# Exchanging the PSUM banks, and the waits in front of them, of the second and third value product of each graph in a four-layer graph network

**Profiler page.** The page is one execution under the profiler, slowest core; times in us unless marked ns, Lnnn a source line. Parts: engine busy times, 40 slices in busy tenths (PEclk is TensorE's granted clock), DMA queues, the critical chain, the costliest instruction groups (busy, mean ns, idle before and its releaser), DMA issues. The chain is left out here.

```text
span 2154.8 us, 34486 instructions
## 1 busy us (share of the span) xinstructions
PE 2077.1 (96%) x12526; PEld 1758.3 (82%) x12526; DVE 1617.7 (75%) x4801; ACT 1503.3 (70%) x2984; POOL 772.6 (36%) x888
## 2 busy tenths in 40 slices
PE   6899999999999999999999999999999999999987
PEld 6778797887978878797887978878797887979865
DVE  6687887868778677887868778687887868778653
ACT  6677594967849577594967849577694967859532
POOL 2433334243423424344243423434333343423411
PEclk9999999999999999999999999999999999999999
DMA  3101000010100101001010100101000010100100
GB/s 126 45 21 45 25 14 32 25 45 25 45 25 1 45 25 45 25 6 40 26 45 25 45 25 1 45 25 45 25 30 22 20 45 25 45 6 1 45 6 5
DMA packets 47306, 65.61 MB, mean 30 GB/s; under 512 B 3744, under 2 KB 21536, under 8 KB 47008
## 3 DMA queue, kind: packets, MB, share of 16 engines
q1 hardware_dynamic: 47136, 63.42, 8.9%
HBM read 59.22 MB, written 4.19 MB: 29 GB/s over the span
## 5 line engine op out<-in xcount | busy, mean ns | idle before, releaser
L642 PE MATMUL banks<-F,PT 128*128 128x128 f32 x4096 | 543.8, 276 | 3.1 <-ACT PT L936 2.4
L642 PEld LDWEIGHTS banks<-F,PT 128*128 128x128 f32 x4096 | 509.0, 192 | 18.8 <-DVE PT L1238 4.7
L443 POOL TENSOR_SCALAR U<-U,rden 128x512 f32<-128x512 f32 x192 | 132.5, 698 | 297.2 <-DVE rden L1230 297.2
L1238 DVE COPY PT<-banks 128x512 f32<-128x512 f32 x256 | 175.2, 684 | 77.6 <-PE banks L636 75.3
L971 ACT ACTIVATE F<-banks,dcols 128x512 f32<-128x512 f32 x288 | 195.7, 686 | 49.5 <-PE banks L510 45.6
L936 ACT ACTIVATE PT<-banks 128x512 f32<-128x512 f32 x256 | 151.2, 591 | 85.4 <-PE banks L636 85.4
L443 POOL TENSOR_SCALAR tiles<-tiles,rden 128x512 f32<-128x512 f32 x192 | 137.5, 727 | 134.8 <-DVE rden L1230 134.6
L476 POOL TENSOR_TENSOR HS<-HT,HS 128x512 fp32r<-128x512 f32 x64 | 83.5, 1304 | 240.1 <-ACT HS L1000 240.1
L443 POOL TENSOR_SCALAR adjT<-adjT,rden 128x512 f32<-128x512 f32 x128 | 88.6, 696 | 194.6 <-DVE rden L1230 194.5
L506 PE MATMUL banks<-HS,WH 128*128 128x512 f32 (+1 forms) x368 | 153.0, 416 | 1.5 <-ACT HS L899 1.4
L413 POOL TENSOR_TENSOR rstd<-var,mhalf 128x4 f32<-128x4 f32 x64 | 67.0, 1047 | 240.4 <-DVE var L1138 240.4
(11 more groups left out here) (221 smaller groups left out, 5352.0 us busy)
## 6 DMA issues: line engine op xcount, KB each, us to landing
adjN<-in_adj_dram SPq DMA_DIRECT2D x32, 1024.0 KB, 5.6
adjT<-in_adjt_dram SPq DMA_DIRECT2D x16, 1024.0 KB, 5.5
xin<-in_x_dram SPq DMA_DIRECT2D x18, 256.0 KB, 2.8
out_dram<-X SPq DMA_DIRECT2D x16, 256.0 KB, 5.9
F<-in_wraw_dram SPq DMA_DIRECT2D x1, 1076.0 KB, 9.7
adjT<-in_c2w_dram SPq DMA_DIRECT2D x1, 1024.0 KB, 11.7
PT<-in_fcw_dram SPq DMA_DIRECT2D x1, 512.0 KB, 5.7
PT<-in_fpw_dram SPq DMA_DIRECT2D x1, 512.0 KB, 7.1
```

Of the source, the lines that this page charges most:

```text
L443: pool.tensor_scalar(SC[s][h % RING][:, t, 0:NODES], SC[s][h % RING][:, t, 0:NODES], rden[s][:, h % RING, t:t + 1], 1.0, ALU.mult, ALU.mul ...
L642: last = pe.matmul(B[s][:, 3, part(j)], PT[s][:, k, part(j)], G[s][:, k, h * DIM:(h + 1) * DIM], start=(h == 0 and j == 0 and k == 0), sto ...
L1238: dve.tensor_copy(PT[s][:, j, :], pt_bank(s, j)).then_inc(S["pt_dve"], 1)
```

**Timings so far.**

- median of 3 runs: 2161.02 us (2158.74 to 2164.31)
- profiled execution: 2156.58 us, span 2154.8 us
- TensorE matmul, busy: 2077.1 us (96%)
- TensorE weight load, busy: 1758.3 us (82%)
- VectorE, busy: 1617.7 us (75%)
- ScalarE, busy: 1503.3 us (70%)
- GpSimd, busy: 772.6 us (36%)
- mean granted TensorE clock: 0.994 of full

**Task.**

```
x: (16, 512, 128)   adj: (16, 512, 512)
h = relu(layernorm(x)); x = x + L0(h, adj)   # attention with 8 heads, output projection, sigmoid
h = relu(layernorm(x)); x = x + L1(h, adj)   # masked bilinear attention with a gate
h = relu(layernorm(x)); x = x + L2(h, adj)   # 5 rounds of message passing through a GRU cell
h = relu(layernorm(x)); x = x + L3(h)        # convolution, distance kernel, one GRU cell

L0: feat_proj = h @ fc_w + fc_b, in 8 heads
    q, k = feat_proj @ q_w, feat_proj @ k_w
    attn = softmax(leaky_relu(q + k^T + (1 - adj) * -1e9))
    out  = sigmoid((attn @ feat_proj over the heads) @ fp_w + fp_b + h)
```

**Modification.** The second and the third value product of each graph exchange banks, and with them the waits: product 1 now waits for `kq_rows` and goes into bank 3, product 2 waits for `residual` of graph g-2 and goes into bank 1. From then on bank 1 and bank 3 stay exchanged in the rotation up to product 7. The 16 matmuls of `busy` stay ahead of product 1, and the number and the order of the instructions on all engines stay as they are.

```
@@ -297,7 +297,7 @@
         def value_bank(i):
-            return (2, 1, 3)[i % 3]
+            return (2, 3, 1)[i % 3]
@@ -593,13 +593,13 @@
                     yield
                     if i == 0 and g >= SLOTS:
                         pe.wait_ge(*after("h_new", (g - SLOTS) * (LAYERS2 + 1) + LAYERS2))
-                    if i == 1 and g >= 1:
-                        busy(B[s][:, 0, :], 16)
-                    if i == 1 and g >= SLOTS:
+                    if i == 2 and g >= SLOTS:
                         pe.wait_ge(*own("residual", g - SLOTS, 3))
                     if i == 0 and g == 0:
                         pe.wait_ge(m_low, 1)
-                    if i == 2:
+                    if i == 1:
+                        if g >= 1:
+                            busy(B[s][:, 0, :], 16)
                         pe.wait_ge(*after("kq_rows", g))
                     if i >= 3:
                         pe.wait_ge(*after("g_act" if half else "g_dve", g, (i - 3) // 2 + 1))
```

**Predicted.** VectorE, not TensorE, was taken to bound this stretch. Gains of 0.7 (earlier start), 4.2 (half clock) and 1.4 (graph 6) sum to 6.3 us, from 2156.58 to 2150.3, also for the median; range 2147.0 to 2159.0.

**After the run.** New time over old: 0.995, so faster.

The changed kernel takes 2149.73 us, the median of 4 runs (2148.91 to 2153.45), against 2162.61 us (2158.74 to 2164.31) of the kernel before in the same comparison: a ratio of 0.995 with a 95% interval of 0.9932 to 0.9969. The forecast was 2150.3. The profiled execution of the changed kernel took 2148.91 us, 7.67 less than that of before.

The account below looks back on a forecast made before the run.

Parts of the forecast that it names:

- What bounds: From the key rows to the softmax VectorE, busy 3.37 of 3.40 us, sets the pace; TensorE waits in its chain.
- Product 1 and what is queued behind it: Product 1 starts 0.59 us earlier, idle shrinks from 1.67 to 1.08, and product 2's wait for the residual costs nothing.
- What is late next: Transposes L563 wait for VectorE's normalized tiles, so 0.59 shrinks to 0.07 us in each of ten graphs, together 0.7.
- The half clock: Behind product 1 of graphs 2, 3 and 13 the clock no longer falls: 3 x 1.41 = 4.2 us gained.
- The sentence on the Trainium skill: The skill warns only of longer idle gaps; by it, shortening the gap at three half-clock stretches returns nothing: 2154.3 us.
- Graph 6: The residual comes last here; product 1 and L614 go ahead, product 2 waits for it, and 1.39 us is saved.
- the 2.48 of the upper bound: Gain in us at graph 6 if the clock stays full, with L744 at 768.52 instead of 771.00.
- Graphs 0 and 1: Graph 0: no cost. Graph 1: idle grows from 1.22 to 1.91 us; clock cost 0 or 1.41, taken as 0.
- The sum: Over the whole kernel 0.7 + 4.2 + 1.4 = 6.3 us gained, taking the profiled 2156.58 to 2150.3.
- The median: Stood 4.44 us above the profiled execution, read as some three more half-clock stretches that also go; forecast 2150.3.
- a fixed difference: Alternative reading of the 4.44 us between median and profiled execution: it stays, giving 2154.7; chance 0.06.
- the 5 that were named as a sign of the contrary: Timed runs of the changed kernel still spreading over 5 us would show the forecast wrong.

Follow-up runs that it names:

- the last four kernels: Changed kernel with graph 6's residual first (2146.83 us), with the adjacency step behind the tiles (2146.68), with both (2145.45), with both and low rows earlier (2143.57).

**Why the prediction was right.**

*What bounds.* Right: VectorE bounds this stretch, and TensorE's wait stands in its chain. VectorE takes 4.27 for its stretch instead of 4.29.

*Product 1 and what is queued behind it.* Right: idle 1.04 to 1.07 where 1.08 was worked out, product 2 without a wait at all graphs but 6, and 16.8 us of waits for the key rows where 17 were expected.

*What is late next.* Right in size: L744 at 2.76 to 2.79 behind the last tile in graphs 2 to 15 less 6, by some 0.07 closer than before, as graph 1 had shown. The nine periods that were free of a fall before and can be compared are together 0.57 shorter, 0.06 each. Wrong in how it would be seen: the list of waits shows L563 waiting three times, as before the change, not in most graphs. The wait lies between the four transposes of a group, and shows in the group's length, 1.10 for 0.60.

*The half clock.* Right: the falls of graphs 2, 3 and 13 are gone, and their periods are together 4.1 shorter where 4.2 were taken. That an idle time of 1.07 doesn't let the clock fall was only argued from the nearest rows; now 13 of 13 graphs show it, and so do graphs 2 to 15 of the last four kernels, where no window falls behind 1.03 to 1.08 us; 20 unread matmuls gain nothing on it. The sentence on the Trainium skill ("TensorE: Matmul & The Clock Gate", section "Why this matters for your kernels") weighed a rule by which such gaps cost no clock. The runs speak against it: with 23 unread matmuls, which fill the gap and leave the waits as they were, the falls of graphs 2, 3 and 13 are gone, and with 11 in the changed kernel idle times of 2.2 were followed by the fall at 7 of the 13 graphs other than 6.

*Graph 6.* Right: the period behind it fell by 132.16 - 130.86 = 1.30 where 1.39 was taken. The second idle time is 1.61, and the clock did fall. With the residual moved as well another 130.86 - 128.49 = 2.37 came off, so the 2.48 of the upper bound, which was worked out with the residual in its place, was not reached by this change.

*Graphs 0 and 1.* Right in the profiled execution: L744 of graph 1 stands 2.76 behind the last tile despite an idle time of 1.95. That is luck: of the five profiles with an idle time of 1.9 to 2.0 there, two later kernels' show a fall, and the period behind it was 130.9 instead of 128.1 to 128.3, some 2.7 us. The bound of 1.41 was too small.

*The sum.* 6.3 were worked out and 5.98 stand between graphs 2 and 15. The 7.67 of the two profiled executions hold another 1.0 that lies ahead of the change and 0.7 behind it. The first key rows start anywhere from 20.9 to 23.0 in the ten profiles, so the 1.0 is not to be put down to the change.

*The median.* Right that the 4.44 above the profiled execution are falls of the clock and not a fixed difference: the second profile of the kernel before and the granted clocks of its runs show it, and the median came to 2149.73, not 2154.7. Wrong is the size that was left for the spread: the timed runs still spread over 4.5 us, not far below the 5 that were named as a sign of the contrary. Those with a clock of 0.997 take 2148.9 and 2149.1, those with 0.994 2150.4 and 2153.5. In three profiles of other kernels the clock falls behind product 1 of graph 0 (0.50 to 0.57 in the window), and from graph 0 to graph 1 they take 96.1 to 96.6 instead of 93.8 to 94.8; of the changed kernel's own runs at 0.994 there is no profile, so their cause stays open.

**What to carry to other kernels.**

An idle time of TensorE that lies in another engine's chain can still be worth shortening, for the clock behind it: price the fall from a graph where it fell against one where it held, not from the idle time. To see whether an earlier start carries through, look for a place in the same trace where the engine already waits one step further on; here one graph in sixteen gave the 0.07 that all others came to. When runs of one kernel spread, set their times against the granted clock of each before looking for another cause.

**What the runs showed of the hardware.**

The price of a fall is not one figure. It was 1.3 to 1.4 behind an idle time of 1.67. Where the idle time was 2.2 it was 2.3 to 2.4 at four graphs, at which the fall began earlier in the stretch, and 0.8 at three, at which it began later and the earlier start of product 1 took up the rest.

At the same place and with the same idle time of 1.67 the clock fell 3 times of 13 in one execution and 11 times of 13 in another. In that second execution it fell at six graphs in a row (10 to 15), and the five of these periods that can be read are 129.8 to 129.95, where the periods without a fall are 128.5 to 128.6. With an idle time of 2.2 it fell 7 times of 13, so the length of the idle time alone does not say whether the clock falls; what else decides is open. With an idle time of 1.07 it fell at none of the 13.
